# A graph network on one core: the row fetches of the edge loop are issued two tiles later on TensorE

## The chip, the cores and the metric

The kernel runs on one core of one Trainium2 chip. The metric is the device time of one execution in microseconds (us). TensorE is PE in the rows below (PEld is its weight load), VectorE is DVE, ScalarE is ACT, GpSimd is POOL and SyncE is SP.

## What is computed

The inputs are 3125 nodes with 64 features, and 100,000 edges sorted by target, each with 16 attributes. A first graph layer gathers, for every edge, the transformed features of one end, multiplies them by a filter made from the edge's attributes, and adds the products up at the other end. Three residual dense blocks and a layer norm follow, then two attention layers over the same edges and a second layer norm.

```python
xa = ssp(x)
g = einsum('pr,fr->pf', f_ij, W_att)                 # the filter of each edge
x_i = ssp(xa @ W_i.T + b_i);  x_j = ssp(xa @ W_j.T + b_j)
m = x_i + segment_sum(x_j[idx_j] * g, idx_i)         # gather, multiply, add up
for k in range(3):
    m = m + ssp(m @ dense_W[k].T + dense_b[k]) @ res_W[k].T + res_b[k]
x = layernorm(x + gate * x + ssp(m) @ W_v.T + b_v)
h = transformer_conv(transformer_conv(x, layer1), layer2)
out = layernorm(x + h)
```

## The kernel before

The first layer runs in the edge loop. It takes the edges in 98 groups (NG) of 8 tiles (G) of 128 edges. Each engine has its own hand-written instruction order for a group and waits for the others by counting semaphores; no planner is involved. The loops are rolled (two groups per turn) but the order inside a group is fixed. In what follows "group g" is the group whose messages are being added up, and the matrices for group g+1 are prepared while it runs.

GpSimd issues, for each group, 8 scatters that add edge counts in DRAM (`scatter`, L460) and 6 gathers of rows of 64 features (`gather`, L451): four scatters, three gathers, four scatters, three gathers. The tiles 3 and 7 of each group (`FETCHED`, so NF is 2) aren't gathered by GpSimd. TensorE makes their rows by matmuls: `fetch_rows(g, f)` (L1254) multiplies a one-hot matrix with a table of all node rows, 15 matmuls for each f, into its own PSUM region `rows_out[f]`.

VectorE's order in a group (`compute`, L909 to L939):

- `take_rows` picks the fetched rows out of PSUM: two instructions of L900, one for f = 0 and one for f = 1, then eight of L903. The L900 for f waits for `rows_in_psum` of that f.
- the message (L920), the product of the group's rows and its filters. It waits for GpSimd's gathers, for `take_rows` and for `filters`.
- the message is cut into three bf16 pieces, with two copies by ScalarE (L611, L613) between.
- for each tile s = 0 to 7: five instructions of L939 (`spread`), then `match` (L863) for the next group, with `match_target` (L885) after s = 1 and s = 2, which makes the one-hot matrices that `fetch_rows` of the next group reads.
- after tile 7, small copies for the next group and for GpSimd's queue (`stage_counts`).

TensorE's order in a group (`edge_group`): `sum_tile(g, s)` (L1264, 15 matmuls) adds tile s into five PSUM banks once its spread is done. After tile 0 comes `turn_features(g+1)` (a transpose, L1240), which ScalarE copies out of PSUM (`copy_fT`, L606, semaphore `fT_copied`). After tiles 2 and 3 come `fetch_rows(g+1, 0)` and `fetch_rows(g+1, 1)`, and after tile 4 `filters(g+1)` (L1245, two matmul passes in f32).

When the edge loop is over, TensorE and VectorE go on with the dense blocks and the layer norm, while GpSimd issues the scatters that are left; then the attention layers begin.

Of the kernel before, what the change touches and what calls it, by code (L numbers as in the profile page):

```python
# [57 lines left out]
NF = len(FETCHED)  # L58
# [17 lines left out]
def build(nc, x, src, dst, edge_attr, W_att, W_i, b_i, W_j, b_j, W_v, b_v, rd_W, rd_b, rr_W, rr_b, gate,  # L76
# [19 lines left out]
    with ctx:  # L96
# [7 lines left out]
        def sem(name):  # L104
            if name not in sems:
                sems[name] = ctx.enter_context(nc.semaphore(name))
            return sems[name]
# [1075 lines left out]
        def _(pe):  # L1183
# [51 lines left out]
            def turn_features(g, u, k):  # L1235

                pe.wait_ge(sem(f"f_loaded{u}"), 32 * (k + 1))
                pe.wait_ge(sem("fT_copied"), g)
                pe.wait_ge(sem("rows_taken"), NF * HI * g)
                nc.tensor.transpose(PS[:, 7, 0:EP], f8[u], ident[:, :]).then_inc(sem("fT_in_psum"), 1)  # L1240

            def filters(g):
                pe.wait_ge(sem("fT_copied"), g + 1)
                pe.wait_ge(sem("messages"), g)
                nc.tensor.matmul(PS[:, 6, :], fT, Wblk, start=True, stop=True).then_inc(sem("g_in_psum"), 1)  # L1245

            def fetch_rows(g, f):

                pe.wait_ge(sem("target_matched"), NF * g + f + 1)
                pe.wait_ge(sem("fT_copied"), g + 1)  # L1250
                pe.wait_ge(sem("rows_taken"), NF * HI * g)
                for c in range(5):
                    for i in range(PIECES):
                        ins = nc.tensor.matmul(rows_out[f], target_oh[:, 5 * f + c, :], table[c][:, i].rearrange("p h f -> p (h f)"),  # L1254
                                               start=c == 0 and i == 0, stop=c == 4 and i == PIECES - 1)
                ins.then_inc(sem("rows_in_psum"), 1)

            def sum_tile(g, s, first):

                pe.wait_ge(sem("low_matched"), G * g + s + 1)  # L1260
                pe.wait_ge(sem("tile_spread"), HI * (G * g + s + 1))
                for b in range(HI):
                    for i in range(PIECES):
                        ins = nc.tensor.matmul(PS[:, b, 0:HI * F], onehot[:, s, b * P:b * P + 128], spread[:, s, i].rearrange("p h f -> p (h f)"),  # L1264
                                               start=first and s == 0 and i == 0, stop=False, skip_group_check=True)
                ins.then_inc(sem("tile_summed"), 1)

            def edge_group(g, u, k, first, last):
                for s in range(G):
                    sum_tile(g, s, first)  # L1270
                    if last:
                        continue
                    if s == 0:
                        turn_features(g + 1, 1 - u, k + u)
                    if s in range(2, 2 + NF):
                        fetch_rows(g + 1, s - 2)
                    if s == 4:
                        filters(g + 1)

            turn_features(0, 0, 0)  # L1280
            pe.wait_ge(sem("wblk_ready"), 16 * G)
# [2 lines left out]
            for f in range(NF):  # L1284
                fetch_rows(0, f)
            for u in range(2):
                edge_group(u, u, 0, u == 0, False)
            with pe.Fori(1, NG // 2 - 1) as k:
                for u in range(2):
                    edge_group(2 * k + u, u, k, False, False)  # L1290
            for u in range(2):
                edge_group(NG - 2 + u, u, NG // 2 - 1, False, u == 1)
# [218 lines left out]
```

## Time and profile before

| what | value |
|---|---|
| device time, median of 3 runs | 3639.49 us (3636.61 to 3641.73) |
| the profiled execution's own time | 3639.49 us |
| its span, first to last instruction | 3637.7 us |
| mean granted TensorE clock, of full speed | 0.958 |
| PE / DVE / POOL / ACT busy, share of the span | 87% / 84% / 75% / 20% |
| L1264 (`sum_tile`), 11760 matmuls | 1696.9 us busy |
| L1254 (`fetch_rows`), 2940 matmuls | 277.8 + 194.4 us busy |
| L460 / L451 (scatters / gathers) | 1199.1 / 652.0 us busy |

Busy shares are means over all stages. The edge loop takes about the first two thirds of the span. A row of a timeline gives the start of a run of like instructions in us from the span's start, its length in us, the engine, the line, what it writes and reads, how many instructions it holds, and in brackets how long the engine stood idle before it and what ended that.

### The profile page before, as it was taken

How to read it: one execution, taken by the hardware profiler on the slowest of the kernel's cores; microseconds unless marked ns; L12 is line 12 of the kernel's file. 1: busy time of each engine (PE TensorE's matmuls, PEld its weight loads, DVE VectorE, ACT ScalarE, POOL GpSimd, SP SyncE). 2: the span in 40 equal slices, each digit the busy share in tenths (PEclk: the TensorE clock that was granted, in tenths of full speed). 3: DMA queues.
4: the chain of work that ended last, by engine and by line, in shares of the span. 5: the costliest groups of instructions: out<-in, count | busy, mean ns of one | idle time of the engine just before them, and what ended most of it. 6: DMA issues, size and time to landing. Idle time of an engine off the chain costs nothing.

```text
span 3637.7 us, 62676 instructions
## 1 busy us (share of the span) xinstructions
PE 3173.6 (87%) x20040; PEld 1822.0 (50%) x20040; DVE 3050.3 (84%) x9684; ACT 719.5 (20%) x907; POOL 2722.6 (75%) x1764
## 2 busy tenths in 40 slices
PE   2899999999989998989999999986788888899996
PEld 1566666666666666666666666652222222322222
DVE  3899999989998989989999999867777775887786
ACT  3000000000000000000000000014455554243443
POOL 2288888888888888888888888871688888486884
PEclk6899999999999999999999999987899999999998
DMA  7633333233333333333333333314555442333320
GB/s 276 258 50 49 48 49 47 40 49 49 48 49 44 42 49 49 48 48 45 42 49 49 49 48 49 46 6 96 151 149 148 136 138 85 82 80 87 79 70 9
DMA packets 265753, 271.38 MB, mean 75 GB/s; under 512 B 145252, under 2 KB 224717, under 8 KB 265673
## 3 DMA queue, kind: packets, MB, share of 16 engines
q1 hardware_dynamic: 86035, 159.92, 14.7%
q0 software_dynamic: 131712, 19.76, 12.1%
q10 hardware_dynamic: 47926, 90.67, 8.3%
q8 instruction: 47, 0.77, 0.1%
q14 instruction: 33, 0.27, 0.0%
HBM read 189.11 MB, written 81.07 MB: 74 GB/s over the span
## 4 chain that ended last, share of the span: by engine, by line
POOL 50%; PE 19%; issue 17%; DVE 6%; ACT 3%; DMA 1%; POOLq 0%; DVEq 0%
POOL edge_counts L460 29%; POOL nodes_and_gaps L451 16%; PE PS L1360 6%; PE PS L1383 5%; POOL scores L515 4%; PE PS L1392 3%; POOL counts_and_logs L498 1%; PE PS L1264 1%; DVE scores L1098 1%; DVE PS L1109 1%; DMA edge_counts<-small 1%; DVE counts_and_logs L1084 1%; PE PS L1372 1%; ACT scores L715 1%; PE PS L1366 1%
## 5 line engine op out<-in xcount | busy, mean ns | idle before, releaser
L1264 PE MATMUL PS<-scores 128*128 128x320 bf16 x11760 | 1696.9, 302 | 181.6 <-DVE scores L939 181.6
L1264 PEld LDWEIGHTS PS<-scores 128*128 128x128 bf16 x11760 | 1152.9, 99 | 709.0 <-DVE scores L939 200.7
L460 POOL DMA_INDIRECT edge_counts<-small x752 | 1199.1, 1595 | 260.3 <-issue 228.8
L939 DVE TENSOR_SCALAR scores<-scores,small 128x192 bf16<-128x192 bf16 x3920 | 877.8, 294 | 3.4
L451 POOL DMA_INDIRECT nodes_and_gaps<-xj_rows,small x588 | 652.0, 1109 | 279.4 <-issue 173.7
L515 POOL TENSOR_TENSOR scores<-scores,max_of_targets 125x896 f32<-125x896 f32 x335 | 701.3, 2137 | 189.4 <-ACT max_of_targets L710 140.9
L863 DVE SCALAR_TENSOR_TENSOR scores<-scores,small 128x512 bf16<-128x512 f32 x784 | 572.4, 731 | 23.1 <-DMA scores<-tile_keys 23.1
L1098 DVE TENSOR_TENSOR scores<-PS,counts_and_logs 125x896 f32<-125x896 f32 x350 | 377.6, 1082 | 200.8 <-PE PS L1360 74.5
L1360 PE MATMUL PS<-q_features,k_features 64*125 64x448 f32 x1400 | 365.5, 603 | 73.8 <-DVE scores L1098 71.4
L715 ACT ACTIVATE scores<-scores 125x896 f32<-125x896 f32 x350 | 329.9, 948 | 372.1 <-POOL scores L515 365.2
L611 ACT ACTIVATE scores<-nodes_and_gaps 128x512 bf16<-128x512 f32 x98 | 61.8, 630 | 1642.7 <-DVE nodes_and_gaps L920 1624.4
L1383 PE MATMUL PS<-scores,v_nodes 125*64 125x448 f32 x1400 | 347.7, 581 | 40.8 <-ACT scores L715 36.4
L1109 DVE TENSOR_TENSOR PS<-PS,scores 125x896 f32<-125x896 f32 x322 | 350.6, 1089 | 0.0
L909 DVE TENSOR_SCALAR scores<-scores,small 128x632 bf16<-128x632 f16 x784 | 289.6, 390 | 0.0
L1254 PE MATMUL PS<-q_features,scores 125*128 125x320 bf16 x1764 | 277.8, 301 | 10.1 <-issue 10.1
L1360 PEld LDWEIGHTS PS<-q_features,k_features 64*125 64x125 f32 x1400 | 109.4, 188 | 325.9 <-DVE scores L1098 207.7
L1254 PEld LDWEIGHTS PS<-q_features,scores 125*128 125x128 bf16 x1764 | 173.5, 98 | 83.4 <-issue 11.6
L1383 PEld LDWEIGHTS PS<-scores,v_nodes 125*64 125x64 f32 x1400 | 72.2, 138 | 268.6 <-ACT scores L715 137.9
L1254 PE MATMUL PS<-k_features,scores 125*128 125x320 bf16 x1176 | 194.4, 300 | 0.0
L1392 PE MATMUL PS<-scores,dense_weights 125*32 125x448 f32 x1400 | 181.9, 572 | 0.0
L903 DVE SCALAR_TENSOR_TENSOR nodes_and_gaps<-PS,small,nodes_and_gaps 128x64 f32<-128x64 f32 x784 | 158.4, 274 | 0.0
L920 DVE TENSOR_TENSOR nodes_and_gaps<-nodes_and_gaps,PS 128x512 f32<-128x512 f32 x98 | 67.3, 687 | 101.8 <-DMA nodes_and_gaps<-xj_rows,small 92.1
(191 smaller groups left out, 1925.4 us busy)
## 6 DMA issues: line engine op xcount, KB each, us to landing
counts_and_logs<-edge_counts SPq DMA_DIRECT2D x70, 980.0 KB
scores<-tile_keys ACTq DMA_DIRECT2D x98, 512.0 KB
edge_counts<-counts_and_logs SPq DMA_DIRECT2D x50, 766.0 KB
edge_counts<-counts_and_logs SPq DMA_DIRECT2D x35, 980.0 KB
running_max<-fetch_targets ACTq DMA_DIRECT2D x49, 312.5 KB
max_of_targets<-fetch_targets ACTq DMA_DIRECT2D x49, 312.5 KB
edge_counts<-small POOLq DMA_INDIRECT x752
nodes_and_gaps<-xj_rows,small POOLq DMA_INDIRECT x588
```

The lines of the kernel that those rows point to most:

```text
L451: pool.indirect_dma_start(gx[u][:, s * F:(s + 1) * F], None, xj_dram, bass.IndirectOffsetOnAxis(ap=dcur[u][:, s:s + 1], axis=0)).then_inc( ...
L460: pool.indirect_dma_start(cnt_dram, bass.IndirectOffsetOnAxis(ap=index[:, s:s + 1], axis=0), value[:, s:s + 1], None, compute_op=ALU.add). ...
L515: nc.gpsimd.tensor_tensor(t, t, MB, ALU.subtract).then_inc(sem("shifted"), 1)
L715: nc.scalar.activation(t, t, ACT.Exp).then_inc(sem("weighed"), 1)
L863: nc.vector.scalar_tensor_tensor(ranked[:, s % 2, :], key_rows[u][:, r * ROUND * EP:(r + 1) * ROUND * EP], keyc[:, s:s + 1], lowh[:, EP * ...
L939: nc.vector.tensor_scalar(spread[:, s, :, h, :], pieces[:, :, s * F:(s + 1) * F], hi_is[:, h, s:s + 1], None, ALU.mult).then_inc(sem("tile ...
L1098: nc.vector.tensor_tensor(Ts[:, n % SLOTS], score_slot[slot_of(g, i)], C5[k % CBUFS][:, i % QN].unsqueeze(1).to_broadcast([P, HEADS, D]), ...
L1109: nc.vector.tensor_tensor(RM if i == NT - 1 else RP, RP, Ts[:, n % SLOTS], ALU.max).then_inc(sem("max_run"), 1)
L1254: ins = nc.tensor.matmul(rows_out[f], target_oh[:, 5 * f + c, :], table[c][:, i].rearrange("p h f -> p (h f)"), start=c == 0 and i == 0, s ...
L1264: ins = nc.tensor.matmul(PS[:, b, 0:HI * F], onehot[:, s, b * P:b * P + 128], spread[:, s, i].rearrange("p h f -> p (h f)"), start=first a ...
L1360: ins = nc.tensor.matmul(score_slot[slot_of(g, i)][:, h, :], kT[q, i * P:(i + 1) * P], qT[q, c * D:(c + 1) * D], start=True, stop=True)
L1383: nc.tensor.matmul(AO[F * h:F * h + F, :], V[:, i, h, :], Ts[:, n % SLOTS, h, :], start=i == 0, stop=i == NT - 1, skip_group_check=True)
```

## The change

On TensorE, inside `edge_group`, the two `fetch_rows` of the next group move from behind tiles 2 and 3 to behind tiles 4 and 5, and `filters` moves from behind tile 4 to behind tile 3. `fetch_rows` loses its wait for `fT_copied`. No other engine's program changes, and no instruction but that wait is added or removed.

```diff
             def fetch_rows(g, f):
 
                 pe.wait_ge(sem("target_matched"), NF * g + f + 1)
-                pe.wait_ge(sem("fT_copied"), g + 1)
                 pe.wait_ge(sem("rows_taken"), NF * HI * g)
...
                     if s == 0:
                         turn_features(g + 1, 1 - u, k + u)
-                    if s in range(2, 2 + NF):
-                        fetch_rows(g + 1, s - 2)
-                    if s == 4:
+                    if s == 3:
                         filters(g + 1)
+                    if s in range(4, 4 + NF):
+                        fetch_rows(g + 1, s - 4)
```

## Rows read from the trace of the kernel before

**Rows 1.** The chain that ended last, 108 to 2400 us, by line.

```profile
by line: POOL edge_counts L460 45.6%; POOL nodes_and_gaps L451 24.9%; issue 23.8%; DMA edge_counts<-small 1.9%; PE PS L1264 1.4%; DVE scores L939 0.4%; PE PS L1254 0.4%; DVE scores L863 0.2%; POOLq L481 0.2%; POOLq L467 0.2%; POOLq L448 0.2
```

**Rows 2.** The message (L920): count, first and last start, its waits.

```profile
L920 DVE TENSOR_TENSOR nodes_and_gaps<-nodes_and_gaps,PS x98: 686/687/689, 108.8 to 2400.5; 128x512 f32<-128x512 f32 x98
...
  DMA nodes_and_gaps<-xj_rows,small: 92.1, 70
```

**Rows 3.** Timeline of TensorE's matmuls, one group of the edge loop.

```profile
1007.90 2.21 PE L1264 MATMUL PS<-scores 128*128 128x320 bf16 x15 [2.50 <-DVE scores L939]
1009.95 0.27 PE L1240 MATMUL PS<-identity,scores 128*128 128x128 f32 x1
1010.06 4.24 PE L1264 MATMUL PS<-scores 128*128 128x320 bf16 x30
1014.13 1.41 PE L1254 MATMUL PS<-q_features,scores 125*128 125x320 bf16 x9
...
1018.25 1.41 PE L1254 MATMUL PS<-q_features,scores 125*128 125x320 bf16 x9
1019.49 0.99 PE L1254 MATMUL PS<-k_features,scores 125*128 125x320 bf16 x6
...
1022.36 1.02 PE L1245 MATMUL PS<-scores 128*128 128x512 f32 x2
1023.22 6.28 PE L1264 MATMUL PS<-scores 128*128 128x320 bf16 x45
1031.91 1.26 PE L1264 MATMUL PS<-scores 128*128 128x320 bf16 x8 [2.42 <-DVE scores L939]
```

**Rows 4.** Timeline of VectorE and ScalarE, the same group.

```profile
1003.11 0.69 DVE L920 TENSOR_TENSOR nodes_and_gaps<-nodes_and_gaps,PS 128x512 f32<-128x512 f32 x1 [1.26 <-DMA nodes_and_gaps<-xj_rows,small]
...
1006.75 1.09 DVE L939 TENSOR_SCALAR scores<-scores,small 128x192 bf16<-128x192 bf16 x5
...
1010.26 0.28 ACT L606 ACTIVATE scores<-PS 128x128 f32<-128x128 f32 x1 [4.34 <-PE PS L1240]
...
1012.23 1.02 DVE L939 TENSOR_SCALAR scores<-scores,small 128x192 bf16<-128x192 bf16 x5
...
1023.43 0.48 DVE L900 TENSOR_SCALAR nodes_and_gaps<-PS,small 128x64 f32<-128x64 f32 x2
...
1023.82 1.62 DVE L903 SCALAR_TENSOR_TENSOR nodes_and_gaps<-PS,small,nodes_and_gaps 128x64 f32<-128x64 f32 x8
1027.14 0.69 DVE L920 TENSOR_TENSOR nodes_and_gaps<-nodes_and_gaps,PS 128x512 f32<-128x512 f32 x1 [1.70 <-DMA nodes_and_gaps<-xj_rows,small]
```

**Rows 5.** Timeline of VectorE, the messages of two neighbouring groups.

```profile
910.38 0.69 DVE L920 TENSOR_TENSOR nodes_and_gaps<-nodes_and_gaps,PS 128x512 f32<-128x512 f32 x1
...
933.32 0.69 DVE L920 TENSOR_TENSOR nodes_and_gaps<-nodes_and_gaps,PS 128x512 f32<-128x512 f32 x1 [0.31 <-issue]
```

**Rows 6.** Timeline of the first group, where VectorE waits for a fetch.

```profile
105.91 0.99 PE L1254 MATMUL PS<-k_features,scores 125*128 125x320 bf16 x6
106.93 0.28 DVE L900 TENSOR_SCALAR nodes_and_gaps<-PS,small 128x64 f32<-128x64 f32 x1 [2.48 <-PE PS L1254]
...
108.84 0.69 DVE L920 TENSOR_TENSOR nodes_and_gaps<-nodes_and_gaps,PS 128x512 f32<-128x512 f32 x1
```

**Rows 7.** Timeline of TensorE, tile 0 of two other groups.

```profile
344.63 3.78 PE L1264 MATMUL PS<-scores 128*128 128x320 bf16 x15 [2.50 <-DVE scores L939]
...
2333.46 3.29 PE L1264 MATMUL PS<-scores 128*128 128x320 bf16 x15 [2.42 <-DVE scores L939]
```

**Rows 8.** Timeline of GpSimd, the first gather of a half group, two groups.

```profile
893.58 1.02 POOL L451 DMA_INDIRECT nodes_and_gaps<-xj_rows,small  x1 [0.30 <-issue]
...
1009.45 1.55 POOL L451 DMA_INDIRECT nodes_and_gaps<-xj_rows,small  x1 [0.30 <-issue]
```

**Rows 9.** Timelines around the loop's end: TensorE, SyncE's queue.

```profile
2405.37 18.14 PE L1264 MATMUL PS<-scores 128*128 128x320 bf16 x120 [3.44 <-DVE scores L939]
...
2478.23 3.90 SPq L399 DMA_DIRECT2D counts_and_logs<-edge_counts  x6
```

## The prediction

> **What bounds the kernel now.** I read the chain of waits for the edge loop first, since the change touches nothing else. In it GpSimd's scatters, its gathers and the gaps between them hold 94% [rows 1]. So the loop goes at the pace of GpSimd's 14 indirect transfers a group. TensorE and VectorE are both nearly as full, and what counts is how much slack each has inside a group.
>
> Next I took the group's period from the starts of the message, one per group: 98 of them from 108.8 to 2400.5 us, so 97 gaps in 2291.7 us, 23.63 us each [rows 2]. Listed one by one, the gaps fall into two kinds. 63 of them are 23.9 us or more, with a mean of 24.07, such as 1027.14 - 1003.11 = 24.03 [rows 4]. The other 34 have a mean of 22.80, such as 933.32 - 910.38 = 22.94 [rows 5]. In the long kind VectorE stands 1.2 to 1.7 us before the message until a gather has landed [rows 4]; 70 messages wait so, 92.1 us in all [rows 2].
>
> Then TensorE's own order in a group [rows 3]. I count from the group's message at 1003.11, called M. Tile 0 starts at M + 4.79, right behind VectorE's first spread (1006.75 + 1.09). The second fetch ends at 1019.49 + 0.99 = 1020.48, M + 17.37. VectorE comes to `take_rows` at 1023.43, M + 20.32 [rows 4]. So today the fetched rows are ready 2.95 us before they are wanted. TensorE ends tile 7 at 1029.50 and idles 2.42 us until the next tile 0.
>
> **The change part by part.**
>
> *The removed wait* is worth nothing. The copy that it waits for ends at 1010.54 [rows 4], and the first fetch starts at 1014.13 [rows 3]; after the move the copy is even older.
>
> *The filters earlier.* They now start about M + 13.0 instead of M + 19.3. Their only reader is the next message, which in these groups comes later than either. So nothing is gained here. The cost of 0.86 us (1023.22 - 1022.36) is the same, but it now lies ahead of both fetches.
>
> *The fetches later.* Ahead of the second fetch there are now two more tiles and the filters. The unit costs come from starts in rows 3. Tile 0 takes 2.05 us (to 1009.95), the transpose 0.11. Two tiles take 1014.13 - 1010.06 = 4.07, so 2.04 each. Tile and fetch together take 1018.25 - 1014.13 = 4.12, so a fetch takes 2.08 to the next start, and 1020.48 - 1018.25 = 2.23 to its last end. The new order up to the end of the second fetch is:
>
> - tile 0 and transpose: 2.05 + 0.11 = 2.16
> - tiles 1, 2, 3: 6.11
> - filters: 0.86
> - tile 4, first fetch, tile 5: 2.04 + 2.08 + 2.04 = 6.16
> - second fetch: 2.23
>
> The sum is 17.52 us from the start of tile 0. VectorE must be ahead of it. Tiles 3, 4 and 5 now start earlier than before, at about M + 11.0, 13.9 and 18.0. VectorE ends the spread of tile 3 at 1012.23 + 1.02 = M + 10.14 and takes about 1.9 us a tile (5.48 us from the spread of tile 0 to that of tile 3, a little more once its one-hot matrices come in between) [rows 4]. So tile 3 keeps 0.9 us of slack, tiles 4 and 5 more.
>
> With tile 0 at M + 4.79 the second fetch ends at M + 22.31. VectorE wants it at M + 20.3 to M + 20.8. That is a new wait of some 1.5 to 2 us in every group. What it costs behind it is in the first group, where VectorE really waits for this fetch [rows 6]: the fetch ends at 106.90, L900 starts at 106.93 and the message at 108.84. So the message follows the fetch's end by 1.94 us. The new period is 4.79 + 17.52 + 1.94 = 24.25. Where a message isn't held by a gather, tile 0 sometimes comes 0.06 to 0.2 us later, so I take **24.28**.
>
> Behind the waiting L900 stand the message and all eight spreads on VectorE, and TensorE's next tile 0 waits for the first of them. So the chain closes: tile 0, second fetch, message, next tile 0. GpSimd needs 24.07 or 22.80, less than 24.28. It is fed two groups ahead by VectorE, so its gathers will land before they are wanted and the wait for them goes. Both kinds of gap become one: 97 x 24.28 = 2355.2, against 2291.7. That is **+63.5 us**.
>
> *The clock.* Full speed doesn't hold everywhere. At 344.63 tile 0 takes 3.78 us [rows 7] instead of 2.21 [rows 3], with the granted clock at the lower level, 1.2 of 2.4 GHz, after TensorE had been idle 2.50 us. There are 13 such groups, the first and the last of them in rows 7; each costs TensorE 1.4 to 1.7 us, 1.6 in the middle. All 13 follow an idle stretch of 2.35 us or more, of which there are 50. None of the 46 groups with a shorter one (1.54 or less) shows it. Today this costs nothing: the slack of 2.95 us before `take_rows` covers it. After the change the slack is gone and each one counts in full. And every group will have the idle stretch: TensorE ends tile 7 at M + 4.79 + 17.37 (next start after the second fetch) + 4.24 = M + 26.40, and the next tile 0 is at M + 24.28 + 4.79 = M + 29.07, 2.67 us later. At the rate of 13 in 50, 97 groups give 25; with an idle stretch 0.2 us longer than now I take 30. That is 30 x 1.6 = **+48 us**. The bounds are 10 and 50 of them, 16 and 80 us. The first group runs at the lower clock too, and its 2.7 us (tile 0 longer by 1.9, the next tiles by 0.8) come onto the path: **+3 us**.
>
> The Trainium skill ("TensorE: Matmul & The Clock Gate", Part 1: The HAM clock gate) says that the throttled state is the default and that activity lifts it. The trace agrees as far as it goes, 13 in 50 against none in 46. Taken strictly it would make the drop the rule once every group has the longer idle stretch; that is rival 1, and the sum above doesn't use it.
>
> *After the loop.* TensorE ends the last group at 2423.5 and goes on with the dense blocks, which lead to the attention. GpSimd's left-over scatters run beside them, and the loads of the counts, which wait for the last scatter, start at 2478.23 [rows 9]. GpSimd gets its indices from VectorE, so its tail shifts with the loop. The delay passes on whole, and nothing in the later stages gives it back.
>
> The sum is 63.5 + 48 + 3 = 114.5. The profiled execution's time, 3639.49, is the median of the runs too, so the forecast is 3639.5 + 114.5 = **3754 us**, 3.1% more.
>
> **The rivals.**
>
> 1. *The lower clock in most groups.* With the idle stretch at 2.67 us everywhere, the rate isn't 3 in 10 but 6 or more in 10. 60 to 97 drops give 96 to 155 us: 3639.5 + 66.5 + 96 to 155 = 3802 to 3861. For it: the rate goes from none to 13 in 50 between 1.54 and 2.35 us. Against: the one group with 2.65 us shows none, and within 2.35 to 2.53 I see no rise.
>
> 2. *Fewer drops, or part of the wait hidden.* If VectorE gets at the fetched rows sooner than 1.94 us suggests, or the drops stay under 10, the loop costs 20 to 70 us: 3660 to 3710.
>
> 3. *The wait only takes the place of the gather's.* In the long groups VectorE already waits 1.2 to 1.7 us at the message. If the second fetch ended by M + 22.1, the long groups would stay at 24.07, and only the short ones would lose. If it ended by M + 20.9, nothing would change at all: 3639.5. My sum puts it at M + 22.31, and 1.4 us is far more than the error of rows that agree to 0.05 from group to group.
>
> 4. *Faster: GpSimd's gathers become short throughout.* The two kinds of gap differ in GpSimd. The first gather of a group takes 1.55 us in one and 1.02 in the other [rows 8], and so does the second, though they stand within 0.15 us of the same place in VectorE's group. If the new rhythm put them always in the short kind, and the fetch ended before M + 20.9, every gap would be 22.80: 97 x 22.80 = 2211.6, or 80 us less, 3559. The second condition decides, and by the sum above it isn't met. The Trainium skill ("DMA: Bandwidth & Descriptors", SWDGE vs HWDGE vs iDMA) says that VectorE in a 2-port mode locks GpSimd out of the memory where it writes its descriptors. No row here shows which VectorE instruction does it. By that rule a shift could also go the other way, with the third gather of the half at 1.55 as well: then a group of GpSimd is 24.07 + 0.6 = 24.7, which would add 40 us to the loop's 63.5 but hide as much of the drops, and the total stays inside the range below.
>
> **How the numbers follow.** A measurement of this kernel can tell about 0.2% (7 us) from no change. Forecast (3710 to 3802): 0.76. Rival 1: 0.09. Rival 2: 0.07. Rival 3: 0.04 for no change. Rival 4: 0.03. Something else, a smaller loss: 0.01. So slower 0.93, within 0.2% 0.04, faster 0.03. The range is 3705 to 3805: it leaves out rival 1 but for its edge, most of rival 2, and rivals 3 and 4, together about 0.2.
>
> **What would show it.** In the trace after: L900 with a wait for the fetch (L1254) in nearly every group, 1.5 to 2 us, in two separate rows (one instruction for each fetch); the message without a wait for the gathers; message gaps of about 24.3, and 25.9 where tile 0 was slow; an idle stretch of about 2.7 before tile 0; 20 to 45 slow tiles 0; the chain no longer through GpSimd but through L1264, L1254, L903, L920, L939; GpSimd with waits of its own; the attention unchanged. It would be wrong if L900 showed no wait, if gaps of 22.8 remained, or if the loop's 2291.7 us grew by under 60 or over 165.

## The result and the profile after

The changed kernel takes 3719.38 us (median of 4 runs, 3718.41 to 3726.22) against 3640.61 us of the kernel before in the same comparison (4 runs, 3636.61 to 3648.66). The ratio is 1.022, with a 95% interval of 1.021 to 1.024. The change costs 79 us. The forecast was 3754, with a range of 3705 to 3805: the right direction and the right chain, 35 us too much, and most of that in one term, the number of clock drops.

Where the time is, the starts of the message and the busy times by stretch say. First the message in the trace after (count, durations in ns, first and last start), to be read against [rows 2].

```profile
L920 DVE TENSOR_TENSOR nodes_and_gaps<-nodes_and_gaps,PS x98: 686/686/689, 108.2 to 2480.3; 128x512 f32<-128x512 f32 x98
```

The 97 gaps take 2480.3 - 108.2 = 2372.1 us, against 2291.7 before, so the loop has grown by 80.4 us. The span has grown by 3718.6 - 3637.7 = 80.9. The next two fences are the rest of the span, after the last message: start and end, us, then the busy us of TensorE, its weight loads, VectorE, ScalarE and GpSimd with instruction counts, TensorE's clock, the DMA share and GB/s. First the kernel before:

```profile
2400.50:3637.70 1237.20, 1029.36 (x5112) 333.47 (x5110) 908.32 (x949) 542.07 (x582) 863.28 (x407) 0.93 0.36 96
```

Then the changed kernel:

```profile
2480.30:3718.60 1238.30, 1030.88 (x5117) 334.66 (x5115) 908.27 (x949) 542.12 (x582) 860.62 (x406) 0.93 0.36 96
```

They are the same to 1.1 us. The whole difference lies in the loop.

In the loop the waits have changed owner. VectorE's waits in the trace after, from 108 to 2480 us (us in total, times, longest), hold this row, and none at L920:

```profile
DVE nodes_and_gaps L900 <- PE PS L1253: 174.4, 98, 3.8
```

The wait of the message for the gathers, 92.1 us in 70 groups [rows 2], is gone. In its place stands a wait of `take_rows` for the fetch, in 98 of 98 groups. GpSimd now has a wait of its own, for the counts that VectorE hands it; this is its row in the same view.

```profile
POOL edge_counts L460 <- DVE small L852: 130.8, 93, 2.0
```

An ordinary group shows the chain. TensorE's matmuls of the changed kernel, in order of time, from the tile 0 of the group whose message starts at 1015.40 (L1263 is `sum_tile`, L1253 the fetch; these were L1264 and L1254 in [rows 3]):

```profile
1020.27 2.21 PE L1263 MATMUL PS<-scores 128*128 128x320 bf16 x15 [2.68 <-DVE scores L939]
1022.31 0.27 PE L1240 MATMUL PS<-identity,scores 128*128 128x128 f32 x1
1022.42 6.28 PE L1263 MATMUL PS<-scores 128*128 128x320 bf16 x45
1028.54 1.02 PE L1245 MATMUL PS<-scores 128*128 128x512 f32 x2
1029.39 2.20 PE L1263 MATMUL PS<-scores 128*128 128x320 bf16 x15
1031.43 1.41 PE L1253 MATMUL PS<-q_features,scores 125*128 125x320 bf16 x9
...
1033.51 2.20 PE L1263 MATMUL PS<-scores 128*128 128x320 bf16 x15
1035.54 1.41 PE L1253 MATMUL PS<-q_features,scores 125*128 125x320 bf16 x9
1036.79 0.99 PE L1253 MATMUL PS<-k_features,scores 125*128 125x320 bf16 x6
```

From tile 0 to the end of the second fetch it is 1036.79 + 0.99 - 1020.27 = 17.51 us; the forecast's sum was 17.52. In this group tile 0 comes 4.87 us after the message and the gap to the next message is 24.27 us; in the commonest ones (42 of 97, 24.13 us) tile 0 comes at 4.73. What VectorE does at the end of a fetch stands in the timeline of the group before:

```profile
1011.28 1.41 PE L1253 MATMUL PS<-q_features,scores 125*128 125x320 bf16 x9
1011.43 0.28 DVE L900 TENSOR_SCALAR nodes_and_gaps<-PS,small 128x64 f32<-128x64 f32 x1
...
1012.52 0.99 PE L1253 MATMUL PS<-k_features,scores 125*128 125x320 bf16 x6
1013.55 0.28 DVE L900 TENSOR_SCALAR nodes_and_gaps<-PS,small 128x64 f32<-128x64 f32 x1 [1.84 <-PE PS L1253]
1013.75 1.61 DVE L903 SCALAR_TENSOR_TENSOR nodes_and_gaps<-PS,small,nodes_and_gaps 128x64 f32<-128x64 f32 x8
1015.40 0.69 DVE L920 TENSOR_TENSOR nodes_and_gaps<-nodes_and_gaps,PS 128x512 f32<-128x512 f32 x1
```

The fetch ends at 1013.51, L900 starts 0.04 us later, and the message 1.89 us after the fetch's end. So the chain is tile 0, second fetch, L900, message, spread, next tile 0, and nothing in it has slack. The profile's own chain of what ended last doesn't reach back into this loop; the chain is read from the timeline.

The second kind of group is the one in which TensorE falls to its lower clock. Again TensorE, then VectorE, of the changed kernel:

```profile
970.13 3.02 PE L1263 MATMUL PS<-scores 128*128 128x320 bf16 x15 [2.55 <-DVE scores L939]
```

```profile
965.40 0.69 DVE L920 TENSOR_TENSOR nodes_and_gaps<-nodes_and_gaps,PS 128x512 f32<-128x512 f32 x1
...
989.36 0.28 DVE L900 TENSOR_SCALAR nodes_and_gaps<-PS,small 128x64 f32<-128x64 f32 x1 [2.83 <-PE PS L1253]
991.21 0.69 DVE L920 TENSOR_TENSOR nodes_and_gaps<-nodes_and_gaps,PS 128x512 f32<-128x512 f32 x1
```

Tile 0 takes 3.02 us instead of 2.21, the wait at L900 is a full microsecond longer, and the gap is 991.21 - 965.40 = 25.81. I listed all 97 gaps from the starts of the message. The first is 26.70. 15 are about 25.8, one in every six or seven groups. The other 81 lie at 24.1 to 24.3 but for one of 24.54 near the beginning, and average 24.175. The sum against the old mean of 23.63: 97 x 24.175 - 2291.7 = **+53.3**, 15 x 1.64 = **+24.6**, and the first gap **+2.5**; together 80.4.

The +53.3 is not spread evenly. The 34 short groups of the kernel before lose 24.175 - 22.80 = 1.38 us each, 46.8 in all, and the 63 long ones only 24.175 - 24.07 = 0.10 each, 6.5 in all. In the long groups the new wait has in the main taken the place of the gather's.

### The profile page after: what moved, and what is told of

Read it like the earlier page. It is cut to its first block and busy times, and to the rows that moved or that the text cites. A ratio compares the mean times of both kernels' runs of the same rounds, so it can differ in the third digit from the quotient of the medians.

```text
span 3718.6 us, 62675 instructions
## 1 busy us (share of the span) xinstructions
PE 3178.0 (85%) x20040; PEld 1824.0 (49%) x20040; DVE 3052.0 (82%) x9684; ACT 719.5 (19%) x907; POOL 2692.0 (72%) x1764
## 5 line engine op out<-in xcount | busy, mean ns | idle before, releaser
L1263 PE MATMUL PS<-scores 128*128 128x320 bf16 x11760 | 1699.9, 302 | 257.2 <-DVE scores L939 257.2
L1263 PEld LDWEIGHTS PS<-scores 128*128 128x128 bf16 x11760 | 1153.3, 99 | 785.8 <-DVE scores L939 292.4
L460 POOL DMA_INDIRECT edge_counts<-small x752 | 1202.9, 1600 | 365.6 <-issue 234.8
L939 DVE TENSOR_SCALAR scores<-scores,small 128x192 bf16<-128x192 bf16 x3920 | 823.1, 284 | 3.4
L451 POOL DMA_INDIRECT nodes_and_gaps<-xj_rows,small x588 | 618.5, 1052 | 281.3 <-issue 150.2
L1253 PE MATMUL PS<-q_features,scores 125*128 125x320 bf16 x1764 | 277.3, 300 | 10.1 <-issue 10.1
L1253 PEld LDWEIGHTS PS<-q_features,scores 125*128 125x128 bf16 x1764 | 173.4, 98 | 83.0 <-issue 11.7
L900 DVE TENSOR_SCALAR nodes_and_gaps<-PS,small 128x64 f32<-128x64 f32 x196 | 55.6, 284 | 192.6 <-PE PS L1253 180.1
L1253 PE MATMUL PS<-k_features,scores 125*128 125x320 bf16 x1176 | 194.4, 300 | 0.0
```

The lines of the kernel that those rows point to most:

```text
L451: pool.indirect_dma_start(gx[u][:, s * F:(s + 1) * F], None, xj_dram, bass.IndirectOffsetOnAxis(ap=dcur[u][:, s:s + 1], axis=0)).then_inc( ...
L460: pool.indirect_dma_start(cnt_dram, bass.IndirectOffsetOnAxis(ap=index[:, s:s + 1], axis=0), value[:, s:s + 1], None, compute_op=ALU.add). ...
L939: nc.vector.tensor_scalar(spread[:, s, :, h, :], pieces[:, :, s * F:(s + 1) * F], hi_is[:, h, s:s + 1], None, ALU.mult).then_inc(sem("tile ...
```

## The experiments

The expectations call theories by letters. A is the forecast's chain throughout: the late second fetch, with each clock drop added to it. Each text says what the other letters stand for. "Loop" is always the time from the first to the last message in the profiled execution. The ratio goes against runs of the kernel before on the same chip; these have medians from 3617 to 3657 us. The kernel before was traced only where it takes 3639.49 us, 1347.8 more than its loop. In the other traces the time outside the loop is 1343 to 1352 us (1362 in one), so between chips it is the loop that differs, as long as GpSimd sets its pace. By these numbers I estimate the loop of the kernel before at 2269 us beside the first three versions below and filters_behind (3617.10), 2300 beside second_fetch_only, the two changed kernels with filler and behind_padded (3647.94), and 2310 beside the rest (3657.46). Where TensorE sets the pace the loop repeats from chip to chip: 2372.1 in the changed kernel, 2371.8 in second_fetch_only.

**The filters alone.** The kernel before, with the filters moved ahead of the second fetch and nothing else:

```
                    if s == 3:
                        filters(g + 1)
                    if s in range(2, 2 + NF):
                        fetch_rows(g + 1, s - 2)
```

> The kernel before, with its filters issued behind tile 3 and ahead of the second fetch; the fetches stay behind tiles 2 and 3. Theory A (the new time is the second fetch's end: message to tile 0 4.73 us, then the order up to that end, then 1.89 us to the next message, and nothing else): the second fetch ends 0.86 us later than before, at M + 18.2, still ahead of VectorE's M + 20.3, so no wait and 3640 us within 0.3%. Theory B (any later work of TensorE upsets the rhythm that GpSimd's gathers keep with VectorE): slower by 20 us or more without a wait at L900.

It took 3615.96 us, ratio 1.000 (0.998 to 1.001). Its message row, where the loop is 2274.4 us:

```profile
L920 DVE TENSOR_TENSOR nodes_and_gaps<-nodes_and_gaps,PS x98: 686/687/690, 107.7 to 2382.1; 128x512 f32<-128x512 f32 x98
```

The filters' 0.86 us now lie ahead of the second fetch, and that is hidden. 20 groups, the first among them, show a slow tile 0, and they cost nothing that the ratio shows either. So neither the filters' place nor the lower clock costs anything by itself; both need the slack to be gone.

**The fetches one tile later, not two.** The changed kernel with `range(3, 3 + NF)`:

```
                    if s in range(3, 3 + NF):
                        fetch_rows(g + 1, s - 3)
```

> The changed kernel with both fetches one tile earlier, behind tiles 3 and 4 (one tile later than in the kernel before); filters behind tile 3, ahead of the first fetch. Theory A: the second fetch ends at M + 4.73 + 15.48 = M + 20.2, just when VectorE comes to it, so waits of 0 to 0.3 us (up to 1.7 where the TensorE clock is down), which the message would have spent waiting for a gather anyway: 3640 us, at most 15 us above. Theory B (each tile of lateness costs in proportion, or the removed wait and the moved filters cost something of their own): about half of the 79 us, 3680 us.

It took 3624.07 us, ratio 1.002 (1.001 to 1.004); the loop is 2274.5 us. L900 waits in 15 groups, 23.1 us in all, and the gather's wait remains in 32. One step later uses up the slack and no more; the next one costs the 80 us.

**The fetches three tiles later.** The changed kernel with `range(5, 5 + NF)`:

```
                    if s in range(5, 5 + NF):
                        fetch_rows(g + 1, s - 5)
```

> The changed kernel with both fetches one tile later still, behind tiles 5 and 6. Theory A: the period grows by one tile, 24.13 + 2.04 = 26.17 us, which is 198 us over the loop. The idle stretch of TensorE before tile 0 grows from 2.54 to about 4.6 us. If drops of the clock go up with the idle stretch, most of the 97 groups have one instead of 15, at 1.65 us each, up to 135 us more: 3720 + 198 + 0 to 135 = 3918 to 4053 us, most likely near 4030. If the drops depend on something else than the idle stretch, their number stays about 15 and the time is 3918 us.

It took 4078.87 us, ratio 1.128 (1.126 to 1.130). The loop is 2716.4 us, 28.0 a group. In this kernel's timeline every group looks like this one:

```profile
1234.42 3.88 PE L1263 MATMUL PS<-scores 128*128 128x320 bf16 x15 [4.57 <-DVE scores L939]
...
1255.69 0.28 DVE L900 TENSOR_SCALAR nodes_and_gaps<-PS,small 128x64 f32<-128x64 f32 x1 [3.83 <-PE PS L1253]
1257.54 0.69 DVE L920 TENSOR_TENSOR nodes_and_gaps<-nodes_and_gaps,PS 128x512 f32<-128x512 f32 x1
```

The idle stretch before tile 0 is 4.58 us in most groups, and tile 0 is slow in every one: 3.46 us or more in the first and in the 96 behind it. So the share of slow groups does rise with the idle stretch: 15 of 96 at 2.54 us, all at 4.58. The expectation's upper end, 4053 us, was 26 us too low. The loop grew by 344 us against the changed kernel, where 333 were allowed for (198 for the tile, 135 for the drops), and the span outside it is 14 us longer, for which the runs show no cause.

**Only the second fetch late.** The changed kernel with the first fetch back behind tile 2:

```
                    if s == 2:
                        fetch_rows(g + 1, 0)
                    if s == 5:
                        fetch_rows(g + 1, 1)
```

> The changed kernel with the first fetch put back behind tile 2; only the second one stays behind tile 5. Theory A (the end of the second fetch sets the group): the same work lies ahead of that end, so the loop takes the 2372 us of the changed kernel, within 10 us, and the kernel about 3719 us. Rival (the two fetches' places add up, or the first one's L900 matters): about half of the loss, 2330 us for the loop.

It took 3719.42 us, ratio 1.019 (1.017 to 1.022), the same median as the changed kernel. Its loop is 2371.8 us, again with 15 drops and the slow first group:

```profile
L920 DVE TENSOR_TENSOR nodes_and_gaps<-nodes_and_gaps,PS x98: 686/687/689, 108.8 to 2480.6; 128x512 f32<-128x512 f32 x98
```

When the first fetch runs makes no difference. The second one is the whole cost.

**The idle stretch filled.** The changed kernel with 14 matmuls on zeros, which add nothing to the sums, behind tile 7:

```
            def fill(n):
                for _ in range(n):
                    nc.tensor.matmul(PS[:, 0, 0:320], zeros[:, 0:128], zeros,
                                     start=False, stop=False, skip_group_check=True)
...
                    if s == 7:
                        fill(14)
```

> The changed kernel with 14 matmuls on zeros (added to a sum, so nothing changes in it) behind tile 7 of each group, 1.9 us of TensorE work laid into the idle stretch of 2.54 us. Theory A: nothing on the path gets longer, and with 0.6 us of idle left the 15 drops of the clock at 1.67 us each go: the loop takes 2372 - 25 = 2347 us, 25 us less. Rival (drops come from something else than the idle stretch): still about 15 of them and 2372 us. If the added matmuls lie on the path after all: up to 97 x 1.9 = 184 us more.

It took 3695.76 us, ratio 1.014 (1.011 to 1.016). The filler is L1271 in its timeline of TensorE:

```profile
1103.69 2.06 PE L1271 MATMUL PS<-scores 128*128 128x320 bf16 x14
1106.42 1.80 PE L1265 MATMUL PS<-scores 128*128 128x320 bf16 x12 [0.66 <-DVE scores L941]
```

The idle stretch is 0.66 us, no group but the first has a slow tile 0, and the loop is 2344.4 us, 27.7 less than in the changed kernel. This is the price of the 15 drops (24.6 by the gaps; the ordinary gaps are also 0.03 us shorter, 3 us in all). It is got back by giving TensorE more to do.

**The same with three tiles.** The fetches behind tiles 5 and 6, and `fill(28)` behind tile 7.

> The kernel with the fetches behind tiles 5 and 6 (its loop took 28.0 us a group, with the lower clock in every one of the 93 groups found), with 28 matmuls on zeros behind tile 7, 3.8 us, in the idle stretch of 4.6 us. Theory A: the extra over the changed kernel, 3.9 us a group, is 2.04 us of one tile and the rest is the clock. With the drops gone the group takes 24.13 + 2.04 = 26.17 us, the loop 2538 us or about 177 us less than without the matmuls, 3900 us in all. Rival (the clock isn't what costs): no gain from the added work, 4079 us.

It took 3891.51 us, ratio 1.066 (1.064 to 1.069); the loop is 2542.0 us against 2716.4, with idle stretches of 0.77 us and no drop but the first. The 28 matmuls on zeros save 174 us of loop. What is left per group, 26.17 us in most, is the chain of A with one tile more than in the changed kernel: 24.13 + 2.04 = 26.17.

**The filler in the kernel before.** There `fill(12)` behind tile 7.

> The kernel before with 12 matmuls on zeros behind tile 7 of each group (1.6 us into its idle stretch of 1.3 to 2.5 us). Theory A: the 13 drops of the clock in it were hidden by the slack of 2.95 us before VectorE wants the fetched rows, so taking them away gives nothing, and the added work costs nothing while it fits: 3640 us and a loop of 2275 to 2295 us, within 0.3%. If drops cost time there too: about 20 us less.

It took 3651.65 us, ratio 0.999 (0.996 to 1.001), and no tile 0 but the first is slow. The loop is 2309.5 us, above the 2275 to 2295 that was expected, but that range came from loops measured on other chips; the estimate for the kernel before on this one is 2310. The drops were free before the change, as the forecast had it.

**The filters behind the second fetch.** The kernel before, wait kept, with the fetches behind tiles 4 and 5 as in the change, and the filters behind them:

```
                    if s in range(4, 4 + NF):
                        fetch_rows(g + 1, s - 4)
                    if s == 5:
                        filters(g + 1)
```

> The changed order with the filters behind the second fetch instead of ahead of both; the fetches stay behind tiles 4 and 5, and the wait for the copy of the transpose stands before them again (it is long done). Theory A: the filters' 0.86 us leave the path, the second fetch ends at M + 21.4, and the period set by TensorE is 24.13 - 0.86 = 23.27 us. The idle stretch falls to 1.7 us, so there are no drops of the clock. If GpSimd keeps up, the loop takes 97 x 23.27 = 2257 us and the kernel 3604 us; if GpSimd's long kind of group (24.07 us) comes back, it is 3640 us or between. Theory B (only how late the fetches stand, counted in tiles, matters): 3719 us.

It took 3678.27 us, ratio 1.017 (1.016 to 1.019), loop 2330.8 us: A's forecast missed. The gaps alternate between 23.27 and about 24.45 us, but for a few longer ones, most of them beside slow tiles 0. The first is A's: 4.73 + 17.52 - 0.86 + 1.89 = 23.28. The second has 1.2 us more. In the timeline of this kernel two groups in a row show where (POOL L460 is one of GpSimd's scatters, PE L1245 are the filters behind the fetch):

```profile
1258.93 0.99 PE L1254 MATMUL PS<-k_features,scores 125*128 125x320 bf16 x6
1259.17 1.62 POOL L460 DMA_INDIRECT edge_counts<-small  x1 [1.29 <-issue]
...
1259.75 1.02 PE L1245 MATMUL PS<-scores 128*128 128x512 f32 x2
1259.95 0.28 DVE L900 TENSOR_SCALAR nodes_and_gaps<-PS,small 128x64 f32<-128x64 f32 x1 [0.31 <-PE PS L1254]
...
1282.20 0.99 PE L1254 MATMUL PS<-k_features,scores 125*128 125x320 bf16 x6
1282.72 1.62 POOL L460 DMA_INDIRECT edge_counts<-small  x1 [0.30 <-issue]
...
1283.03 1.02 PE L1245 MATMUL PS<-scores 128*128 128x512 f32 x2
...
1284.39 0.28 DVE L900 TENSOR_SCALAR nodes_and_gaps<-PS,small 128x64 f32<-128x64 f32 x1 [1.98 <-PE PS L1254]
```

In the first group the fetch ends at 1259.92 and L900 starts 0.03 us later. In the second it ends at 1283.19, 0.47 us after the scatter began, and L900 starts only at 1284.39, 1.20 us late and 0.05 us after the end of the scatter (1284.34). 42 of the 98 messages lag so; the rest of the L900 start within 0.04 us. In the changed kernel all of them do; there the fetch ends 1.3 us or more after the start of a scatter in all but two groups.

The lag doesn't arise in VectorE. The trace also holds the times at which semaphores are raised. The one that L900 waits for (`rows_in_psum`) is raised at 1259.93 in the first group, 0.01 us after the fetch has ended, and at 1284.37 in the second, 1.18 us after it. L900 starts 0.02 us behind it in both. In all 42 lagging groups L900 starts 0.02 to 0.03 us behind its semaphore. TensorE isn't held up either: the filters start 0.82 and 0.83 us after the row of the fetch does, and the interval is the same in every group, lagging or not. Only the signal that the fetch is done comes late.

**Is it the phase against the scatter?** Theory C took the lag to come whenever the fetch ends in the first half microsecond of a scatter. To try it, three matmuls on zeros (`fill(3)` at `s == 5`) push the second fetch 0.4 us later.

> The kernel with the filters behind the second fetch, with 3 matmuls on zeros (0.41 us) put ahead of the second fetch. In that kernel every other group loses 1.2 us: where the fetch ends 0.47 us after GpSimd has begun a scatter, VectorE's L900 starts only when that scatter ends; where it ends 0.8 us after the scatter's begin, it starts at once. Theory C (GpSimd holds VectorE off when both want the same port in the first half microsecond of a scatter): 0.41 us later the fetch misses that moment, the 1.2 us go and 0.41 us come in, 23.7 us in every group: the loop takes about 2310 us instead of 2331, 20 us less although work was added to the path. Rival (the lag comes from TensorE, for example from the filters behind the fetch): the loop gets 0.41 us a group longer, 2371 us.

It took 3735.83 us, ratio 1.024 (1.022 to 1.026), loop 2389.2 us. Both numbers missed. The lag is still there, and longer, as in this group of its timeline:

```profile
1235.85 0.99 PE L1256 MATMUL PS<-k_features,scores 125*128 125x320 bf16 x6
1235.90 1.62 POOL L462 DMA_INDIRECT edge_counts<-small  x1 [0.30 <-issue]
1237.83 1.58 POOL L462 DMA_INDIRECT edge_counts<-small  x1 [0.30 <-issue]
1239.15 0.28 DVE L902 TENSOR_SCALAR nodes_and_gaps<-PS,small 128x64 f32<-128x64 f32 x1 [3.08 <-remote]
```

Here the fetch ends at 1236.84, 0.94 us into a scatter, and L900's counterpart comes 2.3 us later, past that scatter's end at 1237.52. 26 messages lag, 17 by 2.3 us or a little more and 9 by 1.6. Again the semaphore is what is late (raised at 1239.13 here), and L900 follows it by 0.02 to 0.03 us. So C fell, in its phase and in its picture of a VectorE held off at a port: no fixed phase and no wait for one scatter's end describes both runs. In filters_behind alone, three fetches that end 0.44 to 0.47 us into a scatter don't lag. The longer lag is followed by an idle stretch of about 4 us on TensorE and, in 17 of 17 groups, a clock drop; behind the lag of 1.6 us it is 3 of 9. This kernel has 21 slow tiles 0 against 10 in filters_behind, and part of the 58 us between the two loops is theirs.

**Without the scatters.** The same kernel as filters_behind, but the scatters of the loop are left out: GpSimd only counts their semaphore up, so the counts of edges stay at their fill value.

```
-                pool.indirect_dma_start(cnt_dram, bass.IndirectOffsetOnAxis(ap=index[:, s:s + 1], axis=0),
-                                        value[:, s:s + 1], None, compute_op=ALU.add
-                                        ).then_inc(sem("count_added"), 16)
+                pool.sem_inc(sem("count_added"), 16)
```

> The kernel with the filters behind the second fetch, without GpSimd's scatters (as in the run beside it, a bare increment of the semaphore in the place of each). Theory C (GpSimd's scatters make VectorE's L900 start up to 1.3 or 2.3 us after the fetch it waits for has ended): no lag is left, all 97 gaps are 23.27 us, which TensorE's order sets, with few or no drops of the clock since the idle stretch is 1.7 us in every group: a loop of 2257 to 2262 us, against 2331 with the scatters. Rival (the lag comes from TensorE's or VectorE's own instruction stream, such as the order filters behind fetch): the lag of 1.2 us stays in every other group, a loop near 2315 us or more.

It took 3616.42 us in its one run, with a loop of 2273.4 us. Its timeline of TensorE and the VectorE instruction that waits:

```profile
1113.10 0.99 PE L1252 MATMUL PS<-k_features,scores 125*128 125x320 bf16 x6
```

```profile
1114.12 0.28 DVE L898 TENSOR_SCALAR nodes_and_gaps<-PS,small 128x64 f32<-128x64 f32 x1 [1.13 <-PE PS L1252]
```

The lag is 0.03 us here and 0.03 to 0.04 in all 98 groups. The gaps are 23.42: that is A's 23.28 with tile 0 at M + 4.88 instead of 4.73, which the expectation had too low. So the lag belongs to GpSimd's scatters. By what path a scatter delays TensorE's signal is open.

**The kernel before without its scatters.** The same edit in the kernel before; the counts of edges are left out here too.

> The kernel before without GpSimd's scatters of the edge counts (each is replaced by a bare increment of its semaphore, so the counts that the attention reads stay at their fill value). Theory A (GpSimd sets the pace of the loop before): the gaps of 24.07 us go, no message waits for a gather, and each group takes the 22.7 to 22.9 us that VectorE's own work takes: a loop of 97 x 22.8 = 2212 us, instead of 2275 to 2292. Rival (VectorE or TensorE set the pace anyway): the loop stays within 20 us of 2292.

It took 3521.51 us in one run, where the kernel before takes 3657.46. The windows of the loop, first of the kernel before, then of this one (columns as above):

```profile
108.80:2400.50 2291.70, 2115.41 (x14832) 1469.72 (x14833) 2103.94 (x8625) 149.17 (x291) 1839.89 (x1330) 0.99 0.33 52
```

```profile
108.60:2282.10 2173.50, 2107.59 (x14799) 1453.91 (x14800) 2070.83 (x8625) 149.16 (x291) 605.78 (x576) 1.00 0.19 55
```

The gaps are 22.41 us on average, 22.2 and 22.7 in turn, below even the short kind of 22.80, and no message waits for a gather. GpSimd did set the pace of the loop before. What stands right behind it is VectorE, 2070.83 of 2173.50 us busy; in this kernel's own chain its spreads and matches alone hold 49%. VectorE's own busy time is 33 us shorter too, with the same 8625 instructions.

**GpSimd's order.** The kernel before, with the three gathers of each half group ahead of its four scatters instead of behind them:

```
                    for e in range(ROUND):
                        if s + e not in FETCHED:
                            gather(g, u, s + e)
                    if scatters:
                        for e in range(ROUND):
                            scatter(g - BEHIND, s + e, cidx[u], cnt[u])
```

> The kernel before with GpSimd's order in each half group turned round: three gathers first, then four scatters. The gathers then land some 7 us before their message. Theory A (GpSimd's busy time per group, 22.8 or 24.07 us, sets the pace, not the moment at which a gather lands): if the long kind of group comes back in the new place, the loop stays at 2275 to 2292 us; if the gathers no longer meet VectorE's instructions that stretch them from 1.0 to 1.55 us, the loop is 97 x 22.8 = 2212 us and the kernel up to 75 us faster, 3565 us. Rival (only the landing is late): 3565 us in any case.

It took 3640.95 us, ratio 0.996 (0.994 to 0.998): the only version with nothing left out that beats the kernel before, by 0.4%. The message still waits for a gather in 74 groups, 101.4 us in all, in this kernel's waits of VectorE:

```profile
DVE nodes_and_gaps L920 <- DMA nodes_and_gaps<-xj_rows,small: 101.4, 74, 1.8
```

When GpSimd sets the pace by its busy time, the order inside it is worth little.

Not tried: the removal of the wait for `fT_copied` by itself, with all fetches in their old places. The matmuls of the filters carry that wait too, and in the change they stand ahead of every fetch; without them there, nothing would order the fetch behind ScalarE's copy. (In second_fetch_only the first fetch does stand ahead of them without the wait; there the copy is long done, but nothing enforces it.)

## Why the forecast held, and where it was off

- **The removed wait, worth 0.** Nothing in the trace after contradicts it, but no run isolates it.
- **The filters earlier, no gain, 0.86 us ahead of the second fetch.** Shown. Free alone (filters_only), and with them behind the fetch the gaps that don't lag are 23.27 instead of 24.13 us, 0.86 less: once the slack is gone they cost what they take.
- **The second fetch's end at M + 22.31.** It came at M + 22.24 in the commonest groups. The 17.52 us of TensorE's order were 17.51. Tile 0 came at M + 4.73, not 4.79.
- **The message 1.94 us behind it.** 1.89.
- **The period of 24.28, +63.5 us.** 24.175 and +53.3. Both small terms above erred the same way, and the forecast's allowance for a later tile 0 was too large. An error of 0.1 us a group is 10 us in 97.
- **The clock drops, 30 x 1.6 = +48 us.** This is the term that was mis-sized: 15 drops, +24.6 us, and fewer than the 20 to 45 slow tiles 0 that the forecast gave as its sign. The price was right (1.64, and idle_filled gives 27.7 us in all). The number was not. The rate of 13 in 50 came from groups of an irregular rhythm, and I raised it for an idle stretch of 2.67 us. The stretch is 2.54, hardly longer than in the groups that it came from (up to 2.53, and one of 2.65), and the drops fall in every sixth or seventh group, evenly. Why the rate is lower stays open. The length of the stretch alone doesn't set it: between 2.3 and 2.7 us it is 17 of 30 in filters_only and 25 of 48 in gathers_first. The time lies inside the range by a part of the range that the sum didn't need: with only 10 drops it gives 3639.5 + 63.5 + 16 + 3 = 3722 us, more than the 3719.4 measured, since the period was put too long as well. The Trainium skill ("TensorE: Matmul & The Clock Gate", Part 1: The HAM clock gate) has the throttled state as the default, to which TensorE returns when activity ceases. That agrees with the 96 of 96 at about 4.58 us; at 2.54 us it is 15 of 96, so rival 1, which took it strictly, was wrong here, but it would have been right one step further on.
- **The first group, +3.** +2.5.
- **After the loop, nothing given back.** 1238.3 against 1237.2 us.
- **Rival 2** (fewer drops, or part hidden): the truth lies between it and the forecast; its limit was under 10 drops. **Rival 3** (the wait only takes the place of the gather's) is what the fetch one tile later does: 1.002. It has a part in the change too: 22.24 is hardly past the 22.1 at which the long groups begin to pay, so these lose 6.5 us in all and the short ones 46.8. For no change at all the fetch would have had to end by M + 20.9. **Rival 4** (shorter gathers): the gathers did get shorter, 1052 ns on average by this row of the trace after (1109 before), and it brought nothing, since the second fetch sets the pace.

```profile
L451 POOL DMA_INDIRECT nodes_and_gaps<-xj_rows,small x588 | 618.5, 1052 | 281.3 <-issue 150.2
```

## What to carry to other kernels

Before work is moved later in a rolled loop, look up how long its result lies ready before its reader comes. Here it was 2.95 us; one tile later cost 0.2%, two tiles 2.2%, three 12.8%, and the cost was paid by another engine, at `take_rows`. When a chain closes around TensorE with no slack, each fall of its clock counts in full: a few matmuls on zeros in the idle stretch are worth trying, and the rate of such drops is better given as a range than carried over from groups of another rhythm.

## What the runs showed of the hardware

- An idle stretch of 2.54 us between 21 us of matmuls brought TensorE to the lower clock in one group of six or seven (15 of 96), about 4 us in 17 of 17 groups of behind_padded, 4.58 us in every group (96 of 96), and in the three kernels with the filler in the idle stretch, where 0.65 to 0.8 us is left of it in most groups, none after the first. At 2.3 to 2.7 us the share differs between kernels (15 of 94 in the changed one, 25 of 48 in gathers_first). More matmuls made the kernel with the fetches three tiles later 174 us faster in the loop.
- GpSimd's scatters can delay TensorE's signal that a matmul is done, and with it the VectorE instruction that waits: 1.2 us in 42 of 98 groups of filters_behind, 1.6 to 2.4 us in 26 groups of behind_padded, and 0.03 to 0.04 us in all 98 once the scatters were gone. TensorE's next matmuls start on time, and L900 starts 0.02 to 0.03 us behind its semaphore. The Trainium skill ("SBUF — State Buffer", Who interferes with whom) says that a VectorE instruction with at most one SBUF input and outside the 2-port modes doesn't contend with GpSimd. The trace agrees as far as L900 goes, which reads its tensor from PSUM and only a column of multipliers from SBUF: it takes 283 to 287 ns whether it came late or not. How a scatter delays the signal isn't settled.
